# Audio tower with a routed expert layer: half of the row turning and four gate operations moved to later places

## What was changed

The turning of the second half's rows moves from ahead of the first fillers to behind the counting products, and eight fillers follow it in place of fourteen. On VectorE, the four operations that split the gates into three parts move from ahead of the row lists to behind the list of experts.

```diff
@@ TensorE
             turn_centred(0)
-            turn_centred(1)
             for n in range(4, CHOSEN - 2, 4):
                 pe.wait_ge(route_step, n)
                 keep_warm(pe, 3)
...
             mm = pe.matmul(pos, before_b, chosen, start=False, stop=True, skip_group_check=True)
             mm.then_inc(count_done, 1)
-
-            keep_warm(pe, 14)
+            turn_centred(1)
+
+            keep_warm(pe, 8)
@@ VectorE
             step(dve.tensor_tensor(shared, shared, over(norm[:, 1, :], 1, [TT, TOPK, NT]), ALU.mult))
-            step(dve.tensor_copy(gate_parts[:, 0, :], gates))
-            step(dve.tensor_tensor(gate_left, gates, gate_parts[:, 0, :], ALU.subtract))
-            step(dve.tensor_copy(gate_parts[:, 1, :], gate_left))
-            step(dve.tensor_tensor(gate_parts[:, 2, :], gate_left, gate_parts[:, 1, :], ALU.subtract))
...
             dve.tensor_scalar(expert_of[:, :], expert_f[0:1, :], NE - 1.0, None, ALU.min).then_inc(experts_set, 1)
+            step(dve.tensor_copy(gate_parts[:, 0, :], gates))
+            step(dve.tensor_tensor(gate_left, gates, gate_parts[:, 0, :], ALU.subtract))
+            step(dve.tensor_copy(gate_parts[:, 1, :], gate_left))
+            step(dve.tensor_tensor(gate_parts[:, 2, :], gate_left, gate_parts[:, 1, :], ALU.subtract))
             for w in range(3):
                 i = dve.tensor_tensor(tile_hot[0:TT, :, 2 + w, :], tile_is[0:TT], over(gate_parts[:, w, :], 2, hot), ALU.mult)
```

## The computation

```python
xt = layernorm(h).reshape(B * S, d)                       # 960 x 256
scores = softmax(xt @ router_w)                           # 8 experts
expert_weights, expert_idx = top_k(scores, 2)
h = gelu(einsum('td,edf->tef', xt, w1)) * einsum('td,edf->tef', xt, v1)
y = einsum('tef,efd->ted', h, w2)
out = sum(expert_weights[:, :, None] * y[chosen experts], axis=1) + bias
```

## Baseline

| | us |
|---|---|
| median of 3 runs | 582.67 (578.74 to 585.77) |
| the profiled execution, its own time | 582.74 |
| its span in the profile | 580.5 |
| TensorE matmul busy | 554.4 (96%) |
| VectorE busy | 303.9 (52%) |
| ScalarE busy | 230.7 (40%) |
| GpSimd busy | 104.4 (18%) |

### Its profile

One profiled execution on the slowest core, in us unless ns is written; L12 is line 12 of the kernel. 1 busy time (PEld: TensorE's weight loads), 2 busy tenths in 40 slices (PEclk: granted clock), 3 DMA queues, 4 the chain that ended last, 5 costly groups with the idle time before them and its releaser, 6 DMA issues.

```text
span 580.5 us, 13522 instructions
## 1 busy us (share of the span) xinstructions
PE 554.4 (96%) x5362; PEld 349.9 (60%) x5363; DVE 303.9 (52%) x527; ACT 230.7 (40%) x371; POOL 104.4 (18%) x98
## 2 busy tenths in 40 slices
PE   9998999999999999998799999999999999899987
PEld 6764666565666656468455555555555576677684
DVE  1353544545454554545644434434434648876796
ACT  1144344343343434334242443433433146764525
POOL 0002111111111102100244121221220110735002
PEclk9999999999999999997999999999999989998889
DMA  8704050514141423002400100110103600000001
GB/s 327 222 8 191 2 211 6 202 36 172 36 172 36 172 72 136 18 14 71 156 23 28 36 36 18 37 34 20 36 27 92 208 1 2 3 2 1 0 1 68
DMA packets 13561, 42.54 MB, mean 73 GB/s; under 512 B 2088, under 2 KB 7776, under 8 KB 12256
## 3 DMA queue, kind: packets, MB, share of 16 engines
q1 hardware_dynamic: 11808, 37.46, 18.3%
q0 software_dynamic: 1728, 4.72, 2.5%
HBM read 36.02 MB, written 6.16 MB: 73 GB/s over the span
## 4 chain that ended last, share of the span: by engine, by line
PE 76%; DVE 10%; issue 7%; ACT 5%; POOL 1%; DVEq 0%; POOLq 0%; ACTq 0%
PE ps L715 16%; PE ps L522 9%; PE ps L592 9%; PE ps L750 8%; PE ps L336 5%; PE ps L547 5%; PE ps L536 3%; PE ps L572 3%; PE ps L734 3%; PE ps L497 2%; PE ps L559 2%; PE ps L315 2%; DVE arena L1301 2%; ACT experts L1232 1%; PE ps L328 1%
## 5 line engine op out<-in xcount | busy, mean ns | idle before, releaser
L715 PE MATMUL ps<-experts,arena 128*64 x304 | 97.0, 462 | 1.2 <-ACT arena L1091 1.2
L719 PE MATMUL ps<-arena 128*64 128x352 f32 x288 | 91.9, 462 | 0.0
L522 PE MATMUL ps<-hn,arena 128*128 128x480 f32 x192 | 83.8, 579 | 3.5 <-ACT arena L1010 0.9
L715 PEld LDWEIGHTS ps<-experts,arena 128*64 128x64 f32 x304 | 40.0, 137 | 42.7 <-issue 37.3
L1280 DVE TENSOR_TENSOR arena<-ps,arena 128x480 f32<-128x480 f32 x32 | 19.6, 653 | 87.9 <-PE ps L536 87.9
L1781 POOL TENSOR_TENSOR arena<-arena,stat 128x960 f32<-128x960 f32 x16 | 28.8, 1800 | 186.4 <-DVE stat L1293 186.4
L522 PEld LDWEIGHTS ps<-hn,arena 128*128 128x128 f32 x192 | 34.4, 189 | 42.5 <-issue 32.8
L592 PE MATMUL ps<-arena 128*128 128x480 f32 x128 | 55.7, 578 | 1.1 <-ACT arena L1044 1.1
L750 PE MATMUL ps<-experts,arena 128*64 x228 | 53.2, 383 | 0.0
L753 PE MATMUL ps<-hn,arena 128*64 128x256 f32 x216 | 50.5, 383 | 0.0
L336 PE MATMUL ps<-mean_w 128*128 128x128 f32 x316 | 45.5, 307 | 3.9 <-ACT experts L1232 2.9
(11 more groups left out here) (237 smaller groups left out, 894.1 us busy)
## 6 DMA issues: line engine op xcount, KB each, us to landing
experts<-experts_dram SPq DMA_DIRECT2D x8, 2176.0 KB, 8.3
arena<-w_qkv_dram SPq DMA_DIRECT2D x8, 512.0 KB, 3.5
arena<-w_out_dram SPq DMA_DIRECT2D x8, 256.0 KB, 2.6
ys<-zeros SPq DMA_DIRECT2D x1, 1920.0 KB, 12.5
arena<-ys SPq DMA_DIRECT2D x4, 480.0 KB, 6.8
experts<-w_up_dram SPq DMA_DIRECT2D x1, 1024.0 KB, 4.8
experts<-w_down_dram SPq DMA_DIRECT2D x1, 1024.0 KB, 6.8
arena<-x_patches_dram SPq DMA_DIRECT2D x2, 480.0 KB, 4.9
```

Source lines behind the costliest of these rows:

```text
L522: mm = pe.matmul(bank(banks[n]), w_qkv[:, k, col:col + P], hn[:, k, c * GC:(c + 1) * GC, 0:GRP], start=(k == 0), stop=(k == DK - 1))
L715: mm = pe.matmul(ps[0:HALF, j, 0:FH], x_T[:, b, k, 0:HALF], experts[:, e, k * 2 * F + j * FH:k * 2 * F + (j + 1) * FH], start=(k == 0), st ...
L719: mm = pe.matmul(ps[HALF:P, j, 0:FH], x_T[:, b, k, HALF:P], up_b[:, k, j * FH:(j + 1) * FH], start=(k == 0), stop=(k == DK - 1))
```

## Measured

Change in run time: +0.36%.

The changed kernel takes 583.65 us (median of 20 runs, 581.67 to 586.69), the kernel before 582.17 us (20 runs, 578.74 to 585.77). The ratio is 1.0036, 95% interval 1.0019 to 1.0054: slower by 2.1 us, 1.1 to 3.1. The ratio and its interval come from the single runs of both kernels, not from the two medians, which lie 1.5 us apart. The profiled execution has a span of 582.2 us (580.5 before).

The account below looks back on a forecast made before the run. It took a serial TensorE-VectorE chain before the first expert tile, no engine full, as the bound, with everything behind TensorE bound. Gate lists 0.6 us earlier left 0.3 us; it predicted 582.2 us, range 579.0 to 585.5.

Parts of the forecast that it names:

- a gain of about 0.3 us: Start of the gate turning: 0.3 us left of the gate lists' 0.6, everything behind TensorE bound and shifting by that.
- this path: Second half's row copies about 1 us later, and with them the row store, the queued low-rank load and the low-rank products.
- 1.15 us of products and some 1.3 us of fillers: TensorE's low-rank products and the fillers behind them, expected to run from 278.5 us.
- TensorE free near 281.0 us: End of low-rank products and fillers, ahead of the gate turning, which started at 281.30 us before.
- The counts were to come 1.0 us earlier: Counting products: moving half the turning passes takes away 1.75 us; with fillers still at the low clock, counts 1.0 us earlier.
- 269.1: Expected end in us of the fillers ahead of the counting products, 270.10 before.
- The gate lists were to come 0.6 us earlier: VectorE's L1423: row lists 1.45 us earlier, less 0.84 us for the four operations now ahead of it.
- about 0.4: Row lists on VectorE: of 0.84 us gained by moving four operations, this many us lost waiting for the slot products.
- its way to the slower side: Longer pause and late low-rank products bring the low clock into the first expert tile, about 3 us: 585.5 us; slower chance 0.05.

## Looking back

### Why the prediction was wrong

The forecast was 582.2 us, a gain of about 0.3 us; the change costs 2.1 us (1.1 to 3.1). The time lies in the range given, the direction was wrong. (The 582.67 us on record less 0.3 is 582.4; the forecast does not say where its other 0.2 us came from.)

**The main cause.** The low-rank load comes late. The second half's rows are turned later, so they are copied later (to 272.13 us, before 270.69) and stored later; the load of the low-rank weights is queued behind that store, and TensorE's low-rank products wait 1.88 us for it and begin at 278.80 instead of 277.43. With that load made early and nothing else undone, the kernel took 580.93 us beside 580.96 for the kernel before (ratio 0.9986, 0.9957 to 1.0014). With the load alone delayed in the kernel before, it took 584.44 us beside 581.79 (1.0043, 1.0013 to 1.0073).

**The step that failed.** The prediction saw this path, and expected the products near 278.5 us; they began at 278.80. It then let "1.15 us of products and some 1.3 us of fillers" follow and had TensorE free near 281.0 us. They took 2.09 and 2.27 us, and TensorE was free at 283.16. The durations had been read from one execution at the full clock. Before, these were the rows:

```profile
278.51 1.38 PE L336 MATMUL ps<-mean_w 128*128 128x128 f32 x10
...
281.30 0.61 PE L677 MATMUL ps<-arena 120*128 120x57 bf16 x16 [1.40 <-DVE arena L1423]
```

Products and fillers took 279.89 - 277.43 = 2.46 us and ended at 279.89, and TensorE then waited 1.40 us for the gate lists; that wait could have hidden a load 1.37 us late. At the low clock it is not there: 1.37 us later and 4.36 - 2.46 = 1.9 us longer, less the 1.40, is, but for rounding, the 1.86 us by which the gate turning (the products that turn the gate lists, L677 at 281.30) moved; 0.53 of it came back up to the first up product, at 285.88 instead of 284.55. In two profiled kernels whose TensorE program was that of before (only the gate operations moved; only the load made early), the clock fell in the same place and the gate turning began 0.5 and 0.7 us after the lists were ready. So the slack that the prediction spent is not there in every execution. Over whole executions the low clock was also rarer before: the mean granted clock was 0.979 or more in 25 of the 58 runs of the kernel before that were timed beside the experiments, but in none of 20 of the changed kernel and none of 12 with the load alone delayed (5 of 12 with the load made early in the changed kernel). Which stretch makes that difference, these means do not say.

What the late load would cost at the full clock was not seen in any run. By the rows, 278.80 + 2.46 = 281.26 us, against lists at 281.15 and a gate turning that began at 281.30 before: an estimate of no loss, only the small gain gone. So the late load and the low clock seem to be needed together. Nor does the low clock alone make the loss: with the load early, the products took 2.09 us too, and TensorE still had to wait 0.51 us for the lists.

The Trainium skill's page "TensorE: Matmul & The Clock Gate" (section "What's actually happening") has the two rates of 1.2 and 2.4 GHz, and says of a kernel's first products that how many run at the lower rate differs from run to run. The traces show the like in the middle of a kernel: over 274 to 278 us, 1.00 in one execution and 0.50 and 0.53 in two others, with the same TensorE program.

**Smaller steps.** The counts were to come 1.0 us earlier; VectorE's wait for them fell from 1.13 to 0.40 us, a gain of 0.7. The fillers ahead of the counting products took 2.37 us at the low clock and ended at 269.53, not 269.1. The gate lists were to come 0.6 us earlier and came 0.3 us earlier (L1423, which writes them, starts 14.68 us after the first turning pass, 14.96 before): 0.3 us is missing from the counts, and VectorE's new wait for the slot products, where the four moved operations had filled the time, was 0.52 us and not about 0.4. All of this was worth nothing in the profiled execution, as TensorE was the later one.

The prediction did name the low clock as its way to the slower side, but put it into the first expert tile, at about 3 us for which it gave no row. It fell on the low-rank products and was over before that tile (clock 1.00 over 284 to 293 us).

**Off the first tile.** From the first up product on, both kernels run the expert loop in the same time: the scaling of one of the last tiles starts at 448.54 and 449.87 us, still 1.33 us apart. Behind it the distance changes, so the end of one profile says little: 0.21 us are left at 463 us (one step of that is in the last section), and 1.7 us stand at the end. Nor is the whole loss seen in the stretch itself: from the first turning pass to the first up product the changed kernel took 20.66 us, against 19.50 before at the full clock, and against 20.14 and 20.20 in the two kernels named above that had the low clock and no late load. So 0.5 to 1.2 us of the 2.1 are seen there; where the rest lies is open.

With the early load, two transfers in a row, the store's 3.54 us and the load's 3.05, left the chain. The Trainium skill's page "DMA: Bandwidth & Descriptors" (section "Rules for kernel authors") advises to issue a transfer early and wait for it late; the trace agrees, and here that was worth the whole loss.

### What to carry to other kernels

Before work is moved behind a wait, follow what it releases through copies, stores and queue order to the next wait; here a load that needed nothing of the moved work hung on it, only because it reused the stored rows' place. Count a slack at the lower clock too, when the stretch is one with pauses: 1.4 us of it in one execution was none in others. An operation that fills a wait costs nothing for as long as the wait lasts, and taking it away gains only what is beyond the wait (here 0.84 us of operations left, and 0.52 us of waiting came).

### What the runs showed of the hardware

The low clock is not the change's own mark: over 274 to 278 us it was granted 1.00 in the kernel before and 0.50 and 0.53 in kernels with the same TensorE program. All three had the same pause of TensorE ahead of the slot products, 2.09 or 2.10 us; behind it the clock fell in two of the three executions.

One conversion on VectorE late in the expert layer has two durations, beside the same fills on GpSimd. The timelines of the kernel before, and then of the changed one:

```profile
453.67 1.98 POOL L1829 MEMSET experts<- 128x512 f32 x4
453.88 1.93 DVE L1510 CAST arena<-arena 128x256 bf16<-128x256 f32 x1
```

```profile
455.00 2.26 POOL L1829 MEMSET experts<- 128x512 f32 x4
455.20 0.52 DVE L1510 CAST arena<-arena 128x256 bf16<-128x256 f32 x1
```

Where the fills take 1.98 us the conversion takes 1.93; where they take 2.26 us it takes 0.52. The same form with no fill beside it takes 0.29. The long one was in three of the eight profiled kernels (before, and the two of its variants in which only the load was moved), the short one in the other five; from the conversion's start to the next additions to `h` (L1433) it is 4.43 us before and 3.49 us after, so it gives the changed kernel 0.94 us back in these profiles. What decides it was not tried. The Trainium skill's page "SBUF — State Buffer" (section "Who interferes with whom") says that conversions can take a port pair shared with GpSimd, and that whoever issues first holds it for the whole instruction while the other blocks. The durations agree with one blocking the other for the length of the fills; the order does not show, since the fills start first in both records.
